# The last row tile of a quantised feed-forward layer: its hidden rows transposed on TensorE instead of by DMA

## The chip, the core and the metric

The kernel runs on one core of one Trainium2 chip. The metric is the device time of one execution in microseconds; the time before is the median of three runs. A profile of one further execution shows where that time goes.

## What is computed

Rows of `x` (2048 rows of 512) pass through two layers. In the first, each row is normalised and goes through one of four experts that its token id names. In the second, all rows go through a feed-forward layer whose inputs and weights are quantised; this is the part that the change touches:

```python
def activation_quant(x, num_bits=8):
    s = qp / jnp.clip(jnp.max(jnp.abs(xf), axis=-1, keepdims=True), EPS, None)
    return (jnp.clip(jnp.round(xf * s), qn, qp) / s).astype(x.dtype)
...
h = jax.nn.silu(bit_linear(x, w_gate)) * bit_linear(x, w_up)
h = rms_norm(h, ln_weight)
return bit_linear(h, w_down)
...
x = x + _L0_ffn_ref(_layernorm(x, axis=-1), L0_ffn_w_gate, L0_ffn_w_up, L0_ffn_w_down, L0_ffn_ln_weight)
```

`bit_linear` quantises its input per row: the row's largest absolute value gives a scale, and each value is multiplied by it and rounded to an integer of at most 127.

## The kernel before, in words

The second layer works on 16 tiles of 128 rows (`NT` = 16), tile u in `step(u, par)` of every engine, software-pipelined: an engine's step u holds pieces of tiles u-3 to u+2. Each engine has its instructions in a fixed, hand-written order, and semaphores join them; all run from `step(0)` to a last step in which only the last tile is left. A tile's path is:

- TensorE (PE), `gate_up`: four chunks c of 512 columns of the gate and the up product (line 888). ScalarE (ACT), `silu` (line 662), and VectorE (DVE), `hidden` (line 1254), make the chunk's hidden values `h`. GpSimd (POOL), `weigh` (line 496), multiplies them by the norm's weights into `hw`.
- ACT, `square`: the sum of squares, by half rows. DVE, `hidden_max` (line 1261): the largest absolute value of each half row (1024 columns), then `hidden_both`, `hidden_inv` and `hidden_factor` (lines 1270, 1275, 1282). The last waits for POOL's `h_scalars` (lines 505 and 507), the row's root of the mean square. From these comes the quantising factor (semaphore `v_f`).
- ACT, `tile_qi` (line 682): `hw` times the factor, written as int16, which rounds. DVE, `hidden_q` (line 1290): int16 cast to bf16, `qh`. The SP queue, `tile_qT` (line 400): a DMA transposes `qh` into `qT`. For the last tile (`halves`), these three go in two halves of 1024 columns, so that the first half's DMA can start ahead of the second's cast.
- PE, `down` (line 903): 16 matmuls of 512 columns with `qT` as the stationary operand. They stand in steps u+2 and u+3 of a tile u, in four parts, between the `gate_up` chunks of later tiles. DVE, `result` (line 1298): scale and add the residual. POOL, `scatter` (line 525): the rows go out by an indirect DMA. There are two buffers `res`, so `result(u)` waits until `scatter(u-2)` has landed (`out_ok`), and `scatter(u)` waits for the same semaphore.

At the end, once tile 15 has no later tile behind it, the order of PE is: the 16 matmuls of `down` of tile 14, then 14 matmuls whose results nobody reads (`KEEP_WARM`, line 917), then the 16 of `down` of tile 15. The pieces of `down` for that tile wait for the two halves of the DMA:

```python
if len(halves(u)) == 2 and part == 0:
    pe.wait_ge(qT_first, 16)
elif part == (NC // 2 if len(halves(u)) == 2 else 0):
    pe.wait_ge(qT_ok[par], 8 * (u - par) + 16)
```

POOL's step 15 ends with `scatter(12)`, and its step 16 begins with `h_scalars` of tile 15.

## Time and profile before

| | us |
|---|---|
| median of 3 runs | 345.69 |
| lowest and highest run | 344.44, 347.81 |
| the profiled execution, its own time | 344.62 |
| its span, first to last instruction | 342.9 |

Read it so: the span is what the trace covers; 1.7 us of the profiled execution's time lie around it. The rows further below have times counted from the span's start. In a view of waits, the text in brackets says how long the engine was idle before an instruction and which instruction's end released it. "PEclk" is the granted clock of TensorE, where 1.00 is the upper of its two levels (2.4 GHz) and 0.50 the lower (1.2 GHz).

### The profile page before, as it was taken

What the parts mean: (1) busy time and instruction counts of PE and PEld (TensorE: products, weight loads), DVE (VectorE), ACT (ScalarE), POOL (GpSimd) and SP (SyncE); (2) the same over time, 40 slices, a digit from 0 to 9 for tenths busy, and PEclk for the clock granted to TensorE, in tenths of its full rate; (3) what the DMA queues carried; (4) which work ended last, traced back from release to release, by engine and by line L of the source; (5) the groups of instructions that cost most, each with busy time, mean ns of one, the idle gap of its engine ahead of it and who ended that gap; (6) DMA issues with size and microseconds to landing.
All of it is one profiled execution on the core that took longest, in us unless ns stands there. A gap on an engine that the chain in (4) does not pass through costs nothing. (4 is left out here: it accounts for less than half of the span.)

```text
span 342.9 us, 5603 instructions
## 1 busy us (share of the span) xinstructions
PE 308.5 (90%) x1499; PEld 152.8 (45%) x1500; DVE 270.8 (79%) x579; ACT 215.5 (63%) x303; POOL 207.1 (60%) x276
## 2 busy tenths in 40 slices
PE   2595789999999999989979999999999999999873
PEld 2543445555544545544434444344444444444331
DVE  5849666679999999866778888898888898887730
ACT  3745668768557544333777776877768877677620
POOL 2342454653344355211777799799978999799841
PEclk9969899999999999999999999999999999999998
DMA  6898159808996466630042244642343442344360
GB/s 223 309 328 304 32 150 385 324 3 199 206 237 157 87 114 170 124 76 3 14 77 41 53 107 95 76 103 71 91 93 76 107 104 71 90 102 94 67 153 31
DMA packets 77709, 44.14 MB, mean 129 GB/s; under 512 B 68144, under 2 KB 68144, under 8 KB 77552
## 3 DMA queue, kind: packets, MB, share of 16 engines
q1 hardware_dynamic: 74880, 34.62, 41.7%
q0 software_dynamic: 2800, 9.18, 7.8%
q8 instruction: 13, 0.21, 0.2%
q14 instruction: 16, 0.13, 0.1%
HBM read 22.81 MB, written 4.19 MB: 79 GB/s over the span
## 5 line engine op out<-in xcount | busy, mean ns | idle before, releaser
L888 PE MATMUL psum<-WT,STAGE 128*128 128x512 bf16 x512 | 120.0, 379 | 1.9 <-DVE STAGE L1254 1.9
L496 POOL TENSOR_TENSOR STAGE<-STAGE 128x512 f32<-128x512 f32 x64 | 81.3, 1271 | 27.2 <-DVE STAGE L1254 26.8
L888 PEld LDWEIGHTS psum<-WT,STAGE 128*128 128x128 bf16 x512 | 49.9, 98 | 62.6 <-DVE STAGE L1254 2.9
L903 PE MATMUL psum<-WT,CT 128*128 128x512 bf16 x256 | 64.6, 379 | 5.2 <-DMA CT<-STAGE 5.2
L1254 DVE SCALAR_TENSOR_TENSOR STAGE<-psum,sx,STAGE 128x512 f32<-128x512 f32 x64 | 47.9, 748 | 14.9 <-ACT STAGE L662 9.2
L825 PE MATMUL psum<-CT,xT 128*128 x228 | 53.7, 386 | 2.6 <-issue 2.3
L825 PE MATMUL psum<-CT,hT 128*128 x228 | 52.3, 379 | 1.9 <-DVE CT L1077 1.6
L662 ACT ACTIVATE STAGE<-psum,sx 128x512 f32<-128x512 f32 x64 | 43.2, 675 | 14.5 <-PE psum L888 14.5
L682 ACT ACTIVATE STAGE<-STAGE,sh 128x2048 int16<-128x2048 f32 (+1 forms) x17 | 32.2, 1901 | 29.9 <-DVE sh L1282 29.9
L460 POOL TENSOR_TENSOR rx<-ve,half_neg 128x1 f32<-128x1 f32 x19 | 10.6, 556 | 59.2 <-DVE ve L1092 59.2
L903 PEld LDWEIGHTS psum<-WT,CT 128*128 128x128 bf16 x256 | 24.7, 98 | 36.4 <-DMA CT<-STAGE 7.2
L1261 DVE TENSOR_REDUCE sh<-STAGE 128x1 f32<-128x1024 f32 x32 | 38.6, 1206 | 0.3 <-POOL STAGE L496 0.3
L673 ACT ACTIVATE CT<-STAGE 128x1024 bf16<-128x1024 f32 x32 | 33.7, 1052 | 2.9 <-DVE STAGE L1254 2.4
L825 PEld LDWEIGHTS psum<-CT,xT 128*128 128x128 f16 x228 | 22.5, 99 | 28.0 <-issue 7.0
L825 PEld LDWEIGHTS psum<-CT,hT 128*128 128x128 f16 x228 | 22.3, 99 | 25.5 <-issue 2.9
L1306 DVE TENSOR_SCALAR w_tern<-STAGE 128x2048 bf16<-128x2048 int32 x12 | 29.7, 2472 | 0.0
L541 POOL TENSOR_SCALAR STAGE<-STAGE,wscale 128x2048 int32<-128x2048 f32 x12 | 24.6, 2053 | 1.2 <-DVE wscale L1345 1.2
L618 ACT ACTIVATE hT<-psum 128x512 f16<-128x512 f32 x19 | 11.3, 596 | 19.1 <-PE psum L816 19.1
L525 POOL DMA_INDIRECT out_dram<-CT,idx x16 | 17.0, 1063 | 10.5 <-DVE CT L1298 7.9
L1121 DVE SCALAR_TENSOR_TENSOR h_a<-psum,h_scale,g_a 128x512 f32<-128x512 f32 x19 | 14.1, 740 | 11.3 <-ACT g_a L585 11.3
L707 ACT ACTIVATE w_junk<-STAGE 128x2048 bf16<-128x2048 f32 x12 | 23.0, 1913 | 0.0
L610 ACT ACTIVATE xn<-X,nmr,rx 128x512 f32<-128x512 f32 x16 | 13.0, 813 | 14.9 <-POOL nmr L463 14.8
(154 smaller groups left out, 405.0 us busy)
## 6 DMA issues: line engine op xcount, KB each, us to landing
STAGE<-experts_dram SPq DMA_DIRECT2D x4, 1024.0 KB, 9.5
STAGE<-w_gate_dram SPq DMA_DIRECT2D x8, 512.0 KB, 9.7
STAGE<-w_up_dram SPq DMA_DIRECT2D x8, 512.0 KB, 9.3
STAGE<-w_down_dram SPq DMA_DIRECT2D x8, 512.0 KB, 4.7
STAGE<-ln_weight_dram SPq DMA_DIRECT2D x1, 1024.0 KB, 6.4
CT<-STAGE SPq DMA_TRANSPOSE x17, 4.2
X<-x_dram,idx POOLq DMA_INDIRECT x16, 5.5
STAGE<-STAGE SPq DMA_TRANSPOSE x16, 2.4
```

Source lines behind the costliest of these rows:

```text
L496: nc.gpsimd.tensor_tensor(hw[par][:, c * D:(c + 1) * D], h[:, c * D:(c + 1) * D], lnw[:, c * D:(c + 1) * D], ALU.mult).then_inc(hw_ok, 1)
L541: nc.gpsimd.tensor_scalar(w_chunk(c).bitcast(I32), w_chunk(c), col(wscale, c // WN), 0.0, ALU.mult, ALU.add).then_inc(w_int, 1)
L662: nc.scalar.activation(g_b[n % RING], gate_ps[pair(n)], ACT.Silu, scale=sx[:, par, 6:7]).then_inc(gs_ok, 1)
L673: nc.scalar.activation(junk, h[:, half * F // 2:(half + 1) * F // 2], ACT.Square, scale=float(F) ** -0.5 / ROOT_SCALE, accum_out=sh[:, par ...
L682: nc.scalar.activation(qi[:, cols], hw[par][:, cols], ACT.Copy, scale=sh[:, par, 12:13]).then_inc(qi_ok, 1)
L707: nc.scalar.activation(w_junk[:, :], w_chunk(c), ACT.Abs, accum_out=col(wsum, c)).then_inc(w_abs, 1)
L825: last = nc.tensor.matmul(ps, rows[:, part * KC + k, :], CT[:, bass.ds(off + (cpart * KC + k) * D, D)], start=(n == 1), stop=(n == 3 * KC))
L888: last = nc.tensor.matmul(ps[pair(n)].rearrange("p (c i) -> p c i", i=P), qxT[par][:, k, :], block_w[:, k, :, :], start=(k == 0), stop=(k ...
L903: last = nc.tensor.matmul(d_ps[par].rearrange("p (c i) -> p c i", i=P), qT[par][:, k, :], rows_w[:, k, :, :], start=(k == 0), stop=(k == F ...
L1254: nc.vector.scalar_tensor_tensor(h[:, c * D:(c + 1) * D], up_ps[pair(n)], sx[:, par, 7:8], g_b[n % RING], ALU.mult, ALU.mult).then_inc(hb_ ...
L1261: nc.vector.tensor_reduce(sh[:, par, 5 + half:6 + half], hw[par][:, half * F // 2:(half + 1) * F // 2], AXX, ALU.max, apply_absolute_value ...
L1306: nc.vector.tensor_scalar(w_tern[c % 2][:, :], w_chunk(c).bitcast(I32), 1.0, -1.0, ALU.min, ALU.max).then_inc(w_q, 1)
```

## The change

The last tile (tile 15) leaves the path of the others; tiles 0 to 14 keep theirs.

- Maximum (DVE): the first half row's maximum is taken ahead of the last `hidden` instead of behind it. The second half is taken in two pieces of 512 columns, `hidden_max_last`, each as soon as `weigh` has made it, with small combining steps between.
- Rounding (DVE, `hidden_q_last`): four instructions of 512 columns, each `hw` times the factor plus 1.5 x 2^23 in float32, which leaves the rounded integer in the low bits; they overwrite `h`. There is no int16 step on ACT and no cast to bf16.
- Transposing (PE, `last_transposes`): four groups of four 128x128 float32 transposes into four PSUM banks. They stand where the 14 unread matmuls stood, which are gone.
- Copy out of PSUM (`last_out`): the constant is taken off again and the result written as bf16 into `qT`, chunks 0 and 2 by ACT, chunks 1 and 3 by DVE. `down` of tile 15 waits for these instead of for a DMA. No DMA transpose is issued for this tile.
- POOL: `scatter(12)` moves from the end of step 15 into step 16, behind `h_scalars` and `h_steps` of tile 15. One memset of a 128x1 constant is added at the program's start.

The diff, without the lines that only rename a local variable from `last` to `done_by`:

```diff
--- before.py
+++ after.py
@@ -21,6 +21,7 @@
...
 ROOT_SCALE = QMAX / QUANT_EPS
+ROUND = 1.5 * 2.0**23
@@ -80,6 +81,7 @@
...
         half_neg = sb("half_neg", [P, 1], F32)
+        round_neg = sb("round_neg", [P, 1], F32)
         warm = sb("warm", [P, 1], F32)
@@ -275,7 +277,12 @@
...
         qT_ok = [sem(f"qT_ok{i}") for i in range(2)]
-        qT_first = sem("qT_first")
+        hm_part = sem("hm_part")
+        last_q = sem("last_q")
+        last_t = sem("last_t")
+        last_act = sem("last_act")
+        last_dve = sem("last_dve")
+        round_ok = sem("round_ok")
         d_ok = sem("d_ok")
@@ -334,7 +341,7 @@
...
-        KEEP_WARM = 14
+        LAST_PS = [bank[b] for b in (5, 7, 2, 3)]
@@ -350,12 +357,9 @@
...
-        def halves(u):
...
-            if u == NT - 1:
-                return [(i, slice(i * F // 2, (i + 1) * F // 2), slice(i * FK // 2, (i + 1) * FK // 2)) for i in range(2)]
-            return [(0, slice(0, F), slice(0, FK))]
+        def last(u):
...
+            return u == NT - 1
@@ -393,12 +397,7 @@
...
                     sp.wait_ge(y_ok, NS)
-                for i, cols, chunks in halves(u):
-                    if i:
-                        sp.wait_ge(q_ok, u + 1 + i)
-                    first_half = len(halves(u)) == 2 and i == 0
-                    sp.dma_start_transpose(out=qT[par][:, chunks, :], in_=qh[:, cols]).then_inc(
-                        qT_first if first_half else qT_ok[par], 16)
+                sp.dma_start_transpose(out=qT[par], in_=qh).then_inc(qT_ok[par], 16)
@@ -417,7 +416,7 @@
...
                     tile_qxT(u + 1, 1 - par)
-                if live(u - 1):
+                if live(u - 1) and not last(u - 1):
                     tile_qT(u - 1, 1 - par)
@@ -432,6 +431,7 @@
...
             nc.gpsimd.memset(half_neg[:, :], -0.5).then_inc(consts, 1)
+            nc.gpsimd.memset(round_neg[:, :], -ROUND).then_inc(round_ok, 1)
             nc.gpsimd.iota(tpos_i, [[1, CPP]], base=0, channel_multiplier=CPP).then_inc(consts, 1)
@@ -550,6 +550,8 @@
...
                     h_steps(u - 1, 1 - par)
+                if live(u - 1) and last(u - 1):
+                    scatter(u - 4, par)
                 if live(u):
@@ -558,7 +560,7 @@
...
                     weigh(u, par, 3)
-                if live(u - 3):
+                if live(u - 3) and not last(u):
                     scatter(u - 3, 1 - par)
@@ -678,8 +680,16 @@
...
                     act.wait_ge(q_ok, u)
-                for _, cols, _ in halves(u):
-                    nc.scalar.activation(qi[:, cols], hw[par][:, cols], ACT.Copy, scale=sh[:, par, 12:13]).then_inc(qi_ok, 1)
+                nc.scalar.activation(qi, hw[par], ACT.Copy, scale=sh[:, par, 12:13]).then_inc(qi_ok, 1)
...
+            def last_out(c):
...
+                act.wait_ge(round_ok, 1)
+                act.wait_ge(last_t, c + 1)
+                act.wait_ge(d_ok, NT - 2)
+                nc.scalar.activation(qT[(NT - 1) % 2][:, c * KC:(c + 1) * KC, :], LAST_PS[c].rearrange("p (k t) -> p k t", k=KC),
+                                     ACT.Identity, bias=round_neg[:, :]).then_inc(last_act, 1)
@@ -719,7 +729,7 @@
...
                     silu(u, par, 1)
-                if live(u - 1):
+                if live(u - 1) and not last(u - 1):
                     tile_qi(u - 1, 1 - par)
@@ -731,6 +741,8 @@
...
                 step(u, u % 2)
+            last_out(0)
+            last_out(2)
@@ -885,25 +897,38 @@
...
-                if len(halves(u)) == 2 and part == 0:
-                    pe.wait_ge(qT_first, 16)
-                elif part == (NC // 2 if len(halves(u)) == 2 else 0):
+                if last(u):
+                    if part % 2 == 0:
+                        pe.wait_ge(last_act, part // 2 + 1)
+                    else:
+                        pe.wait_ge(last_dve, part // 2 + 1)
+                elif part == 0:
                     pe.wait_ge(qT_ok[par], 8 * (u - par) + 16)
...
+            def last_transposes(c):
...
+                pe.wait_ge(last_q, c + 1)
+                pe.wait_ge(hb_ok, NC * NT)
+                for k in range(KC):
+                    a = (c * KC + k) * P
+                    done_by = nc.tensor.transpose(LAST_PS[c][:, k * P:(k + 1) * P], h[:, a:a + P], ident)
+                done_by.then_inc(last_t, 1)
@@ -911,11 +936,8 @@
...
                 if u == NT + 1:
...
-                    pe.wait_ge(hb_ok, NC * NT)
-                    for _ in range(KEEP_WARM):
-                        last = nc.tensor.matmul(y_ps[0], qT[1 - par][:, 0, :], WT[:, down0:down0 + D], start=True, stop=True)
-                    last.then_inc(kept_warm, 1)
+                    for c in range(NC):
+                        last_transposes(c)
                 for c in range(1, NC):
@@ -1261,6 +1283,42 @@
...
+            def hidden_max_last(u, par, c):
...
+                dve.wait_ge(hw_ok, NC * u + c + 1)
+                to = {2: 6, 3: 9}[c]
+                nc.vector.tensor_reduce(sh[:, par, to:to + 1], hw[par][:, c * D:(c + 1) * D],
+                                        AXX, ALU.max, apply_absolute_value=True).then_inc(hm_ok, 1)
...
+            def hidden_all_last(u, par):
+                s = sh[:, par, :]
+                hidden_max_last(u, par, 2)
+                dve.wait_ge(hm_ok, 2 * (u + 1))
+                nc.vector.tensor_tensor(s[:, 4:5], s[:, 5:6], s[:, 6:7], ALU.max).then_inc(hm_part, 1)
+                hidden_max_last(u, par, 3)
+                dve.wait_ge(hm_ok, 2 * (u + 1) + 1)
+                dve.wait_ge(hm_part, 1)
+                dve.wait_ge(p_a, u - 1)
+                nc.vector.tensor_tensor(s[:, 7:8], s[:, 4:5], s[:, 9:10], ALU.max).then_inc(v_m, 1)
...
+            def hidden_q_last(u, par):
...
+                dve.wait_ge(v_f, u + 1)
+                dve.wait_ge(sq_ok, 2 * (u + 1))
+                for c in range(NC):
+                    cols = slice(c * D, (c + 1) * D)
+                    nc.vector.tensor_scalar(h[:, cols], hw[par][:, cols], sh[:, par, 12:13], ROUND,
+                                            ALU.mult, ALU.add).then_inc(last_q, 1)
...
+            def last_out(c):
...
+                dve.wait_ge(last_t, c + 1)
+                dve.wait_ge(d_ok, NT - 2)
+                nc.vector.tensor_scalar(qT[(NT - 1) % 2][:, c * KC:(c + 1) * KC, :],
+                                        LAST_PS[c].rearrange("p (k t) -> p k t", k=KC),
+                                        -ROUND, None, ALU.add).then_inc(last_dve, 1)
...
             def hidden_both(u, par):
@@ -1282,12 +1340,11 @@
...
             def hidden_q(u, par):
-                for i, cols, _ in halves(u):
-                    dve.wait_ge(qi_ok, u + 1 + i)
-                    if past(u, 1) and i == 0:
...
-                        dve.wait_ge(qT_ok[1 - par], 8 * (u + par))
-                    nc.vector.tensor_copy(qh[:, cols], qi[:, cols]).then_inc(q_ok, 1)
+                dve.wait_ge(qi_ok, u + 1)
+                if past(u, 1):
...
+                    dve.wait_ge(qT_ok[1 - par], 8 * (u + par))
+                nc.vector.tensor_copy(qh, qi).then_inc(q_ok, 1)
@@ -1364,24 +1421,31 @@
...
                     tile_stats(u + 2, par)
-                if live(u - 1):
+                if live(u - 1) and not last(u - 1):
                     hidden_max(u - 1, 1 - par, 1)
...
                     tile_qx(u + 1, 1 - par)
-                if live(u - 1):
+                if live(u - 1) and last(u - 1):
+                    hidden_all_last(u - 1, 1 - par)
+                elif live(u - 1):
                     hidden_both(u - 1, 1 - par)
...
                     hidden_factor(u - 1, 1 - par)
+                if live(u - 1) and last(u - 1):
+                    hidden_q_last(u - 1, 1 - par)
                 if live(u):
...
                     result(u - 3, 1 - par)
-                if live(u - 1):
+                if live(u - 1) and last(u - 1):
+                    last_out(1)
+                    last_out(3)
+                elif live(u - 1):
                     hidden_q(u - 1, 1 - par)
@@ -1391,7 +1455,10 @@
...
                     tile_inv(u + 2, par)
-                if live(u):
+                if live(u) and last(u):
+                    hidden_max(u, par, 0)
+                    hidden(u, par, 3)
+                elif live(u):
                     hidden(u, par, 3)
                     hidden_max(u, par, 0)
                 if live(u + 2):
```

On PE, at the end of the program, behind the last `gate_up` (line 888). Before (`qT_ok0` is the DMA of tile 14; `qT_first` and `qT_ok1` are the halves of tile 15):

```order
994 L903 MATMUL psum<-WT,CT 128x512 [waits res_ok,qT_ok0]
995 L903 MATMUL psum<-WT,CT 128x512 x15
996 L917 MATMUL psum<-WT,CT 128x512 [waits hb_ok]
997 L917 MATMUL psum<-WT,CT 128x512 x13
998 L903 MATMUL psum<-WT,CT 128x512 [waits res_ok,qT_first]
999 L903 MATMUL psum<-WT,CT 128x512 x7
1000 L903 MATMUL psum<-WT,CT 128x512 [waits qT_ok1]
1001 L903 MATMUL psum<-WT,CT 128x512 x7
```

Now (line 918 is `down`, line 930 a transpose; `last_q` comes from DVE's rounding, `last_act` and `last_dve` from the copies):

```order
994 L918 MATMUL psum<-WT,CT 128x512 [waits res_ok,qT_ok0]
995 L918 MATMUL psum<-WT,CT 128x512 x15
996 L930 MATMUL psum<-ident,STAGE 128x128 [waits hb_ok,last_q]
997 L930 MATMUL psum<-ident,STAGE 128x128 x3
998 L930 MATMUL psum<-ident,STAGE 128x128 [waits hb_ok,last_q]
...
1003 L930 MATMUL psum<-ident,STAGE 128x128 x3
1004 L918 MATMUL psum<-WT,CT 128x512 [waits res_ok,last_act]
1005 L918 MATMUL psum<-WT,CT 128x512 x3
1006 L918 MATMUL psum<-WT,CT 128x512 [waits last_dve]
```

The 14 unread matmuls have given their place to 16 transposes, and the transposes of all four chunks stand ahead of the first matmul of `down` of tile 15.

On DVE, from the last but one `hidden` to the end. Before (line 1254 `hidden`, 1261 `hidden_max`, 1282 the factor, 1298 `result`, 1290 the cast):

```order
561 L1254 SCALAR_TENSOR_TENSOR STAGE<-psum,sx,STAGE 128x512 [waits sq_ok,hw_ok,gu_ok,gs_ok] x2
562 L1261 TENSOR_REDUCE sh<-STAGE 128x1 [waits v_m,hw_ok] x2
563 L1270 TENSOR_TENSOR sh<-sh 128x1 [waits p_a,hm_ok]
564 L1275 RECIPROCAL sh<-sh 128x1 [waits v_m]
565 L1282 TENSOR_SCALAR sh<-sh 128x1 [waits p_r,v_i]
566 L1298 SCALAR_TENSOR_TENSOR CT<-psum,sh,X 128x512 [waits out_ok1,p_d,d_ok]
567 L1290 CAST STAGE<-STAGE 128x1024 [waits qT_ok0,qi_ok]
568 L1290 CAST STAGE<-STAGE 128x1024 [waits qi_ok]
569 L1298 SCALAR_TENSOR_TENSOR CT<-psum,sh,X 128x512 [waits out_ok0,p_d,d_ok]
570 L1298 SCALAR_TENSOR_TENSOR CT<-psum,sh,X 128x512 [waits out_ok1,p_d,d_ok]
```

Now (line 1276 `hidden`, 1283 and 1290 the maxima, 1340 the factor, 1311 the rounding, 1355 `result`, 1318 the copy out of PSUM):

```order
562 L1283 TENSOR_REDUCE sh<-STAGE 128x1 [waits v_m,hw_ok]
563 L1276 SCALAR_TENSOR_TENSOR STAGE<-psum,sx,STAGE 128x512 [waits sq_ok,hw_ok,gu_ok,gs_ok]
564 L1290 TENSOR_REDUCE sh<-STAGE 128x1 [waits hw_ok]
...
566 L1290 TENSOR_REDUCE sh<-STAGE 128x1 [waits hw_ok]
...
569 L1340 TENSOR_SCALAR sh<-sh 128x1 [waits p_r,v_i]
570 L1311 TENSOR_SCALAR STAGE<-STAGE,sh 128x512 [waits sq_ok,v_f]
571 L1311 TENSOR_SCALAR STAGE<-STAGE,sh 128x512 x3
572 L1355 SCALAR_TENSOR_TENSOR CT<-psum,sh,X 128x512 [waits out_ok1,p_d,d_ok]
573 L1318 TENSOR_SCALAR CT<-psum 128x512 [waits d_ok,last_t] x2
574 L1355 SCALAR_TENSOR_TENSOR CT<-psum,sh,X 128x512 [waits out_ok0,p_d,d_ok]
575 L1355 SCALAR_TENSOR_TENSOR CT<-psum,sh,X 128x512 [waits out_ok1,p_d,d_ok]
```

The `result` of tile 13 now stands behind the four rounding instructions, and that of tile 14 behind the two copies out of PSUM.

On POOL, the last rows. Before (line 496 `weigh`, 505 and 507 `h_scalars`, 514 and 518 `h_steps`, 525 `scatter`):

```order
242 L496 TENSOR_TENSOR STAGE<-STAGE 128x512 [waits qi_ok,hb_ok] x2
243 L525 DMA out_dram<-CT,idx 2048x512 [waits res_ok,out_ok0]
244 L505 TENSOR_SCALAR sh<-sh 128x1 [waits v_f,sq_ok]
245 L507 TENSOR_TENSOR sh<-sh,half_neg 128x1 [waits p_v]
246 L514 TENSOR_SCALAR sh<-sh 128x1 [waits p_r,v_m]
247 L518 TENSOR_SCALAR sh<-sh,wq 128x1 [waits res_ok,p_a]
248 L525 DMA out_dram<-CT,idx 2048x512 [waits res_ok,out_ok1]
```

Now:

```order
243 L496 TENSOR_TENSOR STAGE<-STAGE 128x512 [waits qi_ok,hb_ok] x2
244 L505 TENSOR_SCALAR sh<-sh 128x1 [waits v_f,sq_ok]
245 L507 TENSOR_TENSOR sh<-sh,half_neg 128x1 [waits p_v]
246 L514 TENSOR_SCALAR sh<-sh 128x1 [waits p_r,v_m]
247 L518 TENSOR_SCALAR sh<-sh,wq 128x1 [waits res_ok,p_a]
248 L525 DMA out_dram<-CT,idx 2048x512 [waits res_ok,out_ok0]
249 L525 DMA out_dram<-CT,idx 2048x512 [waits res_ok,out_ok1]
```

`scatter(12)` now stands directly ahead of `scatter(13)`, behind an instruction (line 518) that waits for `result(13)`.

## Rows read from the trace of the kernel before

**Rows 1.** Chain of waits that ended last, from 322 us (start us, us, what).

```profile
327.00 1.15 ACT STAGE L682
...
328.64 4.60 DMA CT<-STAGE
...
333.29 3.64 PE psum L903 x16
...
336.95 0.76 DVE CT L1298
...
338.26 1.18 POOLq L61
```

**Rows 2.** Timeline of PE, 318 us to the end (start us, us, what, [idle before]).

```profile
324.76 3.63 PE L903 MATMUL psum<-WT,CT 128*128 128x512 bf16 x16 [0.87 <-DMA CT<-STAGE]
328.44 2.97 PE L917 MATMUL psum<-WT,CT 128*128 128x512 bf16 x13
```

**Rows 3.** Timeline of DVE, 317 us to the end.

```profile
322.26 0.75 DVE L1254 SCALAR_TENSOR_TENSOR STAGE<-psum,sx,STAGE 128x512 f32<-128x512 f32 x1 [1.16 <-ACT STAGE L662]
...
324.39 1.22 DVE L1261 TENSOR_REDUCE sh<-STAGE 128x1 f32<-128x1024 f32 x1 [0.26 <-POOL STAGE L496]
...
326.76 0.21 DVE L1282 TENSOR_SCALAR sh<-sh 128x1 f32<-128x1 f32 x1 [0.75 <-POOL sh L507]
326.89 0.75 DVE L1298 SCALAR_TENSOR_TENSOR CT<-psum,sh,X 128x512 f32<-128x512 f32 x1
```

**Rows 4.** Timeline of POOL, 300 us to the end.

```profile
323.09 1.27 POOL L496 TENSOR_TENSOR STAGE<-STAGE 128x512 f32<-128x512 f32 x1 [0.63 <-DVE STAGE L1254]
324.52 1.07 POOL L525 DMA_INDIRECT out_dram<-CT,idx  x1 [0.17 <-issue]
...
326.07 0.58 POOL L507 TENSOR_TENSOR sh<-sh,half_neg 128x1 f32<-128x1 f32 x1
...
328.54 1.07 POOL L525 DMA_INDIRECT out_dram<-CT,idx  x1 [0.44 <-issue]
...
338.48 0.96 POOL L525 DMA_INDIRECT out_dram<-CT,idx  x1 [6.25 <-DVE CT L1298]
```

**Rows 5.** Busy time in stretches (us; per engine busy us and instructions; PEclk; DMA).

```profile
core 0: us, PE busy (x) PEld busy (x) DVE busy (x) ACT busy (x) POOL busy (x), PEclk, DMA share, GB/s
...
331.40:333.30 1.90, 0.02 (x2) 0.02 (x2) 0.00 (x0) 0.00 (x0) 0.82 (x1) 1.00 1.12 262
...
336.90:339.90 3.00, 0.01 (x1) 0.00 (x0) 0.75 (x1) 0.00 (x0) 0.96 (x1) 1.00 0.00 0
339.90:342.90 3.00, 0.00 (x0) 0.00 (x0) 0.00 (x0) 0.00 (x0) 0.00 (x0) 0.54 0.23 87
```

**Rows 6.** Groups of PE, 9 to 11 us (busy, mean ns; idle).

```profile
L758 PE MATMUL psum<-ident,STAGE 128*128 128x128 f32 x11 | 2.6, 421 | 0.0
```

**Rows 7.** Groups of PE, 12.2 to 13 us.

```profile
L758 PE MATMUL psum<-ident,STAGE 128*128 128x128 f32 x4 | 0.7, 298 | 0.0
```

**Rows 8.** Timeline of PE, 11 to 25 us.

```profile
16.64 1.97 PE L758 MATMUL psum<-ident,STAGE 128*128 128x128 f32 x8 [3.66 <-DVE CT L1077]
18.41 4.46 PE L774 MATMUL psum<-WT 128*128 128x512 f16 x10
```

**Rows 9.** Timeline of PE, 60 to 70 us.

```profile
64.04 0.60 PE L805 MATMUL psum<-ident,xn 128*128 128x128 f32 x4
```

**Rows 10.** Timeline of PE, 32.5 to 33.7 us.

```profile
32.59 1.04 PE L758 MATMUL psum<-ident,STAGE 128*128 128x128 f32 x8
```

**Rows 11.** Line 1306 (durations ns min/median/max).

```profile
L1306 DVE TENSOR_SCALAR w_tern<-STAGE x12: 1217/2731/2827, 75.1 to 147.0; 128x2048 bf16<-128x2048 int32 x12
```

**Rows 12.** Groups by shape, whole span.

```profile
L594 ACT ACTIVATE CT<-psum,scales 128x512 f16<-128x512 f32 x16 | 9.9, 688 | 2.2 <-DVE scales L979 2.2
...
L434 POOL MEMSET half_neg<- 128x1 f32 x1 | 0.1, 99 | 0.3 <-POOLq L1425 0.3
```

**Rows 13.** Line 525, the scatter of results: issue to landing.

```profile
DMA to landing us min/median/max: 2.7/2.8/4.7
```

**Rows 14.** Line 400, DMA transposes of the quantised hidden rows.

```profile
DMA to landing us min/median/max: 4.1/4.2/5.5
```

32 lines of the change are left out of this document (16 added, 16 removed).

## The prediction

> **What bounds the kernel now.** I read the chain of waits that ended last first, from its end backwards, then the timelines of the engines beside it. In the chain [rows 1] the reader is to see one straight line with no second branch: ACT's first int16 half of the last tile at 327.00, a DMA transpose that lands after 4.60 us, 16 matmuls at 333.29 that take 3.64, the last `result` at 336.95, POOL's last scatter. All of it works on tile 15 alone, so what is taken out of this line comes off the time, until another wait ends later. In PE's timeline [rows 2] the 16 matmuls of tile 14 start at 324.76, and the unread matmuls follow them. A matmul in such a row costs (3.63 - 0.38) / 15 = 0.217 us, with 0.38 for the last one's own duration: 2.97 us for 13 recorded ones says the same, (2.97 - 0.38) / 12 = 0.216. So PE is through with tile 14 at 324.76 + 16 x 0.217 = 328.23 and does nothing of use until 333.29. These 5.06 us are what the change can reach; the rest of the program it leaves alone.
>
> **Part 1, factor and scatter.** The largest value of the first half row (1.2 us) moves into DVE's idle 1.16 us ahead of the last `hidden` at 322.26 [rows 3]: up to 0.05 us later there, which I count as nothing. The last piece is half of the 1.22 us of the row at 324.39, so it ends at 325.0 instead of 325.61, and the inverse, two small steps of about 0.2 us each (0.21 for line 1282), is there at 325.4. `scatter(12)` held POOL from 324.36, where `weigh` ends (323.09 + 1.27), to 325.59 [rows 4]; behind it came the root, 0.58 us at 326.07. With the scatter gone from there the root starts 1.23 us earlier, at 324.84, and ends at 325.42. Factor: 325.53 instead of 326.76. But that 1.2 us is not a gain: the next thing that needs it, the first transpose, stands on PE behind tile 14's matmuls, which end at 328.23 whatever DVE does.
>
> **Part 2, rounding on DVE.** Four instructions of 512 float32 columns, SBUF to SBUF. No row shows this form. From below, the same kind of instruction on 2048 columns of another 4-byte type (line 1306) took 1.22 us at its fastest, which is 0.31 for 512; its median is 2.73, or 0.68 [rows 11]. From above, 0.75 for a `result` of 512 columns that also reads PSUM [rows 3]. I take 0.33, near the fastest row, since POOL, whose `weigh` is over by then, leaves DVE more to itself than in most of the program. The four end at 325.75 + 4 x 0.33 = 327.1; with 0.75 at 328.8. PE wants the first at 328.23 and the fourth twelve transposes later. Even at 0.75 both are there (326.5 and 328.8 against 329.55). So this part costs PE nothing at either end of the range. The Trainium skill ("VectorE: DVE Perf Modes", section "The perf-mode tier table") gives float32 `tensor_scalar` in SBUF two elements a cycle, 1227 ns for 2048; the fastest row of line 1306 agrees, and by it the sum is the one with 0.33.
>
> **Part 3, transposes on PE.** Eight float32 transposes take 1.04 us, four take 0.60 [rows 9, 10]: (1.04 - 0.60) / 4 = 0.11 each. Sixteen hold PE for 1.76 us, 328.23 to 329.99.
>
> **Part 4, copies out of PSUM.** Group 0 is done at 328.23 + 0.60 = 328.83. ACT's copy of 512 columns with a scale or bias per row takes 0.69 [rows 12], to 329.55; DVE's is bounded by 0.75. PE is with the transposes until 329.99, so the first copy is hidden by 0.4 us. Group 1 ends at 329.27, its copy at 330.05, and `down` wants it at 330.9; group 3 ends at 330.15, DVE's copy of it by 330.95, wanted at 332.6. Bounds: 0 to 0.3 us of waits, should both engines start late; I take 0.
>
> **Part 5, `down` and the way out.** It starts at 330.0 instead of 333.29, 3.3 us earlier, and takes the same 3.64 us: last matmul at 333.65, `result` at 333.68. Before, the last scatter began 1.53 us behind `result` (338.48 against 336.95) [rows 1, 4], so now at 335.2, and what follows it is fixed.
>
> What now waits are the scatters. `result(13)` stands behind the rounding on DVE and ends at 327.1 + 0.75 = 327.8 (bound: 329.5). The scatter came 0.90 us behind its end before (326.89 + 0.75 = 327.64, then 328.54). So `scatter(12)` goes at 328.7, four microseconds later than before, and `scatter(13)` 1.2 later, at 329.9; at the bound 330.4 and 331.6. Landing takes 2.8 us in the median, 2.7 to 4.7 in all [rows 13]. `result(15)` needs the buffer of `scatter(13)`: free at 332.7, before 333.68. With the slow rounding it is free at 334.4, and the end comes 0.7 later. `result(14)` needs that of `scatter(12)`, at 331.5, and `scatter(14)` then holds POOL to about 334.4, ahead of 335.2.
>
> **Part 6, the start.** One memset of 0.10 us [rows 12] stands on POOL ahead of constants that DVE waits for: 0 to 0.1 us lost, I take 0.03.
>
> Sum: 3.29 - 0.03 = 3.3 us off the profiled execution's 344.62 (span 342.9 and 1.7 around it): 341.3. The median of the runs shown, 345.69, is 1.07 above that execution, and nothing in the change touches where such spread comes from, so the forecast in the measure of the median is 345.69 - 3.3 = 342.4. That is 0.95% less, just short of the 1% that a measurement of this kernel can about tell from no change.
>
> **Rivals.**
>
> A. The scatters end last. For it: `scatter(12)` and `scatter(13)` are now issued back to back, and both `result(14)` and `result(15)` depend on their landing. Against it: the median landing leaves 0.9 us to spare. With rounding at 0.75 the gain is 3.3 - 0.7 = 2.6 us. With the longest landing, 4.7, `scatter(13)` frees its buffer at 329.9 + 4.7 = 334.6 instead of 333.68, and the gain is 2.3 us. The one that took 4.7 was issued at 328.54 beside the DMA transposes, which are gone now. Time: about 343.3.
>
> B. The removed DMA was longer in the timed runs than in the profiled one. Landings of these transposes range to 5.5 us against 4.6 in the chain [rows 14], and PE waited for nothing else. Then 0.9 us more goes: 4.2, time 341.5. Against it: the second half's wait is already in the 4.6, and the median is 4.2.
>
> C. Slower: the clock falls under the transposes. The unread matmuls kept PE fed between tile 14 and tile 15; now PE has 1.76 us of transposes there. If such instructions did not hold the clock and it fell at 328.23, transposes would go at (18.41 - 16.64) / 8 = 0.22 instead of 0.11, 1.8 us more, and matmuls of 512 columns at 4.46 / 10 = 0.45 at most instead of 0.217 [rows 8], 3.7 us more for 16. Then it is 5.5 - 3.3 = 2.2 us slower than before, 347.9. It decides if the fall comes before about 330.5; later than that, less than the whole gain is given back. Against it: with no matmul at all the granted clock stayed at 1.00 from 331.40 to 333.30, and for 3 us behind the last matmul; only from 339.90 on is it down, to a mean of 0.54 [rows 5]. A gap of 1.8 us is shorter than both, even if transposes count as nothing. And they seem to count: between 9 and 11 us, with only float32 transposes running, one took 421 ns, as at the lower level; at 12.2 us one took 298 [rows 6, 7], near the 0.60 - 3 x 0.11 = 0.27 us of one at the upper level [rows 9] (the PEclk column shows nothing of this rise, so durations decide). The Trainium skill says otherwise ("TensorE: Matmul & The Clock Gate", section "Part 4: PE-mode transpose"): a transpose doesn't count as PE-busy the same way and does not bring the full clock. Taken alone that rule would speak for this rival; the trace does not agree with it for these float32 transposes.
>
> D. The copies or the rounding gate PE, because both engines pay more than bounded here. It would take over 0.4 us on the first copy, or rounding above 0.9 an instruction, to show at all; 0.3 to 0.6 us less gain, 342.8. I hold it together with A.
>
> **How the numbers follow.** Forecast 0.55, A with D 0.25, B 0.14, C 0.06. Predicted time 342.4. The range must hold A at 343.3 and B at 341.5 and the spread of the runs themselves: they lie 1.2 below and 2.1 above their median. Below: 341.5 - 0.9 = 340.6. Above: 343.3 + 1.5 = 344.8, which leaves out C and the outer half of the spread. Faster by over 1% needs a time under 342.2: nearly all of B, somewhat under half of the forecast, none of A: 0.39. Slower by over 1% is most unlikely, since C alone comes to 0.6%; with spread 0.03. The rest, 0.58, is within 1%.
>
> **What would show it.** In the profile after: a first transpose directly behind the sixteenth matmul of tile 14, near 328.2; sixteen transposes in 1.8 us; `down` of tile 15 near 330.0 with no idle time ahead of it named after ACT or DVE; rounding instructions of 0.3 to 0.4 us; the last `result` near 333.7, released by PE and not by a scatter's landing; PEclk 1.00 up to there. The forecast is wrong in its reasons if the factor's 1.2 us shows up as gain, if `result(15)` is released by the DMA of `scatter(13)` (A), or if transposes take 0.22 us each (C). It is wrong in size if the tail behind the last `result` is no longer the 1.53 us and what follows.

## The result and the profile after

| | before | changed |
|---|---|---|
| median, us | 345.03 (5 runs) | 341.38 (5 runs) |
| lowest and highest, us | 344.44, 347.81 | 341.18, 342.33 |
| profiled execution: time, span, us | 344.62, 342.9 | 341.18, 339.5 |

The ratio is 0.989, with a 95% interval of 0.9852 to 0.9929: about 1.1% faster, 2.4 to 5.1 us, which lies on either side of the 1% bound. The two runs added to the kernel before brought its median from 345.69 to 345.03.

PE at the end of the changed kernel (timeline; start us, us, what, idle before). It answers to [rows 2] and the chain's PE row in [rows 1]:

```profile
324.54 3.63 PE L918 MATMUL psum<-WT,CT 128*128 128x512 bf16 x16 [0.49 <-DMA CT<-STAGE]
328.00 1.91 PE L930 MATMUL psum<-ident,STAGE 128*128 128x128 f32 x16
329.75 3.62 PE L918 MATMUL psum<-WT,CT 128*128 128x512 bf16 x16
```

Tile 14's `down` starts at 324.54, 0.22 us earlier than before; that start is upstream of all that the change touches, and in the ten other kernels below it lies anywhere from 324.23 to 325.79. So I count from it, in every trace, and call it D; "at D + 3.46" means 3.46 us after it. Sixteen transposes begin at D + 3.46 and the last `down` at 329.75, D + 5.21, where it was at D + 8.53 (333.29 - 324.76). No idle time is named ahead of either: PE now works without a break from D to the end of its last matmul.

DVE in the same stretch, answering to [rows 3]:

```profile
323.79 0.74 DVE L1297 TENSOR_TENSOR sh<-sh 128x1 f32<-128x1 f32 x1
...
325.27 0.16 DVE L1302 TENSOR_TENSOR sh<-sh 128x1 f32<-128x1 f32 x1
...
325.67 0.21 DVE L1340 TENSOR_SCALAR sh<-sh 128x1 f32<-128x1 f32 x1
325.92 1.67 DVE L1311 TENSOR_SCALAR STAGE<-STAGE,sh 128x512 f32<-128x512 f32 x4
327.51 0.74 DVE L1355 SCALAR_TENSOR_TENSOR CT<-psum,sh,X 128x512 f32<-128x512 f32 x1
329.07 0.69 DVE L1318 TENSOR_SCALAR CT<-psum 128x512 bf16<-128x512 f32 x1 [0.82 <-PE psum L930]
...
332.26 0.75 DVE L1355 SCALAR_TENSOR_TENSOR CT<-psum,sh,X 128x512 f32<-128x512 f32 x1 [1.62 <-DMA out_dram<-CT,idx]
333.40 0.75 DVE L1355 SCALAR_TENSOR_TENSOR CT<-psum,sh,X 128x512 f32<-128x512 f32 x1 [0.39 <-PE psum L918]
```

The factor is at D + 1.13 (before D + 2.00). The four rounding instructions take 1.67 us together, the last `result` follows PE's last matmul at 333.40. But look at the one before it, `result(14)` at 332.26: DVE had been idle for 1.62 us and was released by a landing, that of `scatter(12)`. Here is POOL, answering to [rows 4]:

```profile
323.24 1.27 POOL L496 TENSOR_TENSOR STAGE<-STAGE 128x512 f32<-128x512 f32 x1 [1.01 <-DVE STAGE L1276]
...
324.99 0.58 POOL L507 TENSOR_TENSOR sh<-sh,half_neg 128x1 f32<-128x1 f32 x1
...
329.15 1.08 POOL L525 DMA_INDIRECT out_dram<-CT,idx  x1 [0.44 <-issue]
330.54 0.96 POOL L525 DMA_INDIRECT out_dram<-CT,idx  x1 [0.30 <-issue]
333.79 0.95 POOL L525 DMA_INDIRECT out_dram<-CT,idx  x1 [2.29 <-DVE CT L1355]
335.05 0.96 POOL L525 DMA_INDIRECT out_dram<-CT,idx  x1 [0.30 <-issue]
```

`scatter(14)` holds POOL from 333.79 to 334.74, and the last one follows at 335.05, without a wait for anything but the queue. Had it waited for its `result` alone, it would have begun 1.53 us behind 333.40, at 334.93. So the chain that ended last no longer runs over PE (chain of waits, changed kernel; start us, us, what):

```profile
325.92 0.07 DVE STAGE L1311
...
327.60 0.67 DVE CT L1355
...
329.15 2.99 DMA out_dram<-CT,idx
...
332.26 0.76 DVE CT L1355
...
333.79 0.41 POOL out_dram L525
...
334.71 1.30 POOLq L62
```

It runs over the rounding, `result(13)` (327.60), the landing of `scatter(12)` (2.99 us), `result(14)`, and POOL's queue. It ends 0.12 us after PE's line would have (335.05 against 334.93). ACT's first copy out of PSUM is hidden, as the timeline of ACT shows:

```profile
328.69 0.69 ACT L691 ACTIVATE CT<-psum,round_neg 128x512 bf16<-128x512 f32 x1 [4.24 <-issue]
```

It ends at 329.38, 0.37 us before PE wants it.

From D to the start of the last scatter it was 338.48 - 324.76 = 13.72 us and is 335.05 - 324.54 = 10.51 us: 3.21 us gained in the part that the change touches. What follows the last scatter to the end of the span is 4.42 and 4.45 us.

### The profile page after: what moved, and what is told of

It reads as the page before. It is cut to its first block, busy times and chain, and to the rows that moved or that the text cites. A ratio compares the mean times of both kernels' runs of the same rounds, so it can differ in the third digit from the quotient of the medians.

```text
span 339.5 us, 5618 instructions
## 1 busy us (share of the span) xinstructions
PE 307.0 (90%) x1502; PEld 153.2 (45%) x1502; DVE 273.8 (81%) x585; ACT 214.6 (63%) x303; POOL 207.2 (61%) x277
## 4 chain that ended last, share of the span: by engine, by line
PE 55%; DVE 23%; issue 11%; ACT 5%; DMA 4%; POOL 1%; DVEq 1%; POOLq 0%; SPq 0%; ACTq 0%
PE psum L900 21%; PE psum L837 17%; PE psum L918 10%; DVE w_tern L1363 4%; DVE STAGE L1276 3%; ACT STAGE L683 2%; PE psum L770 2%; DVE st L1106 2%; PE psum L786 2%; PE psum L828 2%; DMA STAGE<-experts_dram 2%; DMA CT<-STAGE 2%; DVE h_a L1143 2%; DVE xT L1120 1%; DVE CT L1099 1%
## 5 line engine op out<-in xcount | busy, mean ns | idle before, releaser
L683 ACT ACTIVATE STAGE<-STAGE,sh 128x2048 int16<-128x2048 f32 x15 | 30.0, 2002 | 27.3 <-DVE sh L1340 27.3
L1283 DVE TENSOR_REDUCE sh<-STAGE 128x1 f32<-128x1024 f32 x31 | 37.4, 1205 | 0.0
L675 ACT ACTIVATE CT<-STAGE 128x1024 bf16<-128x1024 f32 x32 | 33.7, 1052 | 3.1 <-DVE STAGE L1276 2.8
L587 ACT ACTIVATE g_a<-psum,z_scale 128x512 f32<-128x512 f32 x19 | 13.0, 685 | 14.8 <-PE psum L837 13.6
```

Of the source, the lines that this page charges most:

```text
L675: nc.scalar.activation(junk, h[:, half * F // 2:(half + 1) * F // 2], ACT.Square, scale=float(F) ** -0.5 / ROOT_SCALE, accum_out=sh[:, par ...
L683: nc.scalar.activation(qi, hw[par], ACT.Copy, scale=sh[:, par, 12:13]).then_inc(qi_ok, 1)
L1283: nc.vector.tensor_reduce(sh[:, par, 5 + half:6 + half], hw[par][:, half * F // 2:(half + 1) * F // 2], AXX, ALU.max, apply_absolute_value ...
```

## The experiments

The time of one execution varies by a per cent from run to run, more than most of what is asked here. So each kernel is read twice: its ratio to the kernel before, and the stretch from D to the start of its last scatter in its trace. The ten experiments were timed in three sets on three chips, each set beside its own runs of the kernel before (medians 345.57, 345.38 and 344.34 us), so their times compare by the ratios and not by the medians.

| kernel | D | factor at D + | last `down` at D + | last scatter at D + | ratio to before (95%) |
|---|---|---|---|---|---|
| before | 324.76 | 2.00 | 8.53 | 13.72 | |
| changed | 324.54 | 1.13 | 5.21 | 10.51 | 0.989 (0.9852 to 0.9929) |
| scatter(12) back | 324.95 | 2.02 | 5.21 | 10.40 | 0.9887 (0.9848 to 0.9926) |
| scatter and maxima back | 325.66 | 2.03 | 5.21 | 10.40 | 0.9853 (0.9813 to 0.9892) |
| early factor, DMA kept | 324.23 | 1.12 | 7.15 and 10.13 | 13.60 | 0.9978 (0.9948 to 1.0009) |
| the same, scatters held | 324.81 | 0.78 | 6.49 | 13.12 | 0.9982 (0.9961 to 1.0004) |
| rounding twice | 325.07 | 0.79 | 5.21 | 12.11 | 0.9896 (0.9854 to 0.9939) |
| reordered scatters | 325.01 | 0.78 | 5.21 | 10.39 | 0.9894 (0.9864 to 0.9923) |
| before, no unread matmuls | 325.79 | 2.01 | 8.51 | 15.90 | 1.0036 (1.0009 to 1.0063) |
| 64 transposes | 324.79 | 0.78 | 10.45 | 15.64 | 1.0046 (1.002 to 1.0072) |
| bf16 transposes | 325.07 | 1.51 | 5.17 | 10.35 | 0.9887 (0.9857 to 0.9917) |
| bf16, pieces shared | 325.04 | 0.97 | 4.53 | 9.73 | 0.9884 (0.9856 to 0.9912) |

D is a good zero for what PE's queue sets, and a poor one for the factor. The factor follows the last `weigh` of tile 15 (the row at 323.24 above), which starts 1.30 us ahead of D in the changed kernel and in the one with the early factor, 1.45 and 1.47 in the two bf16 ones, and 1.63 to 1.67 in the other eight. Counted from that `weigh`, the factor starts 3.66 to 3.68 us later in the four kernels where `scatter(12)` stands ahead of `h_scalars`, and 2.42 to 2.44 in seven of the other eight (2.96 in the first bf16 one). So the factor's lead is 1.24 us, where the column against D shows anything from 0.87 to 1.25.

**Is the earlier factor part of the gain?** First, `scatter(12)` goes back where it was:

```diff
-                if live(u - 1) and last(u - 1):
-                    scatter(u - 4, par)
...
-                if live(u - 3) and not last(u):
+                if live(u - 3):
                     scatter(u - 3, 1 - par)
```

> The changed kernel, but POOL issues scatter(12) at the end of its step 15 again, ahead of h_scalars of tile 15. My theory: the factor comes 1.2 us later (near 326.9 instead of 325.67), the rounding ends near 328.8, still before PE wants its fourth piece (329.3), so down of tile 15 starts at 329.75 as before and the last result stays at 333.4. result(14) no longer waits for a landing, and the last scatter follows its result alone: 334.9 instead of 335.05. Time within 0.2 us of the changed kernel's. Rival, the earlier factor is part of the gain: 1.2 us slower than the changed kernel.

The factor, the transposes and the last `down` in its trace:

```profile
326.97 0.21 DVE L1338 TENSOR_SCALAR sh<-sh 128x1 f32<-128x1 f32 x1 [1.28 <-POOL sh L507]
...
328.42 1.91 PE L928 MATMUL psum<-ident,STAGE 128*128 128x128 f32 x16
...
330.16 3.62 PE L916 MATMUL psum<-WT,CT 128*128 128x512 bf16 x16
```

The factor is 0.9 us later against D (1.23 against the last `weigh`), and the last `down` starts at D + 5.21 to the hundredth as in the changed kernel. The last scatter is 0.11 us sooner: it follows its `result` alone, as PE's line would have it. The theory holds, the rival falls. With the scatter back and the maxima still in pieces, the factor is 3.66 us behind the last `weigh`, and 3.67 before: the earlier maxima gain nothing without the scatter's move.

Then the maxima too:

```diff
-                if live(u - 1) and last(u - 1):
-                    hidden_all_last(u - 1, 1 - par)
-                elif live(u - 1):
+                if live(u - 1):
                     hidden_both(u - 1, 1 - par)
...
-                if live(u) and last(u):
-                    hidden_max(u, par, 0)
-                    hidden(u, par, 3)
-                elif live(u):
+                if live(u):
                     hidden(u, par, 3)
                     hidden_max(u, par, 0)
```

> The changed kernel with two parts undone: scatter(12) back at the end of POOL's step 15, and the maxima as before, in two half rows behind the last hidden. What is left is the rounding, the transposes on TensorE and the copies. My theory: these alone make the whole gain; the factor comes near 327.0, the time is within 0.2 us of the changed kernel's, some 3.3 us under the kernel before. Rival, the earlier maximum and root carry part of it: 1.2 us less gain.

The same again: D + 5.21 and D + 10.40. Its ratio, 0.9853, lies below the changed kernel's, with intervals that overlap, so the time does not tell them apart. Rounding, transposes and copies make the whole gain alone; the other two parts of the change are worth nothing in this place.

**What would those two parts have given on the old path?** The kernel before gets them, and nothing else:

```diff
+                if live(u - 1) and is_last(u - 1):
+                    hidden_all_last(u - 1, 1 - par)
...
+                if live(u - 1) and is_last(u - 1):
+                    scatter(u - 4, par)
...
-                if live(u - 3):
+                if live(u - 3) and not is_last(u):
                     scatter(u - 3, 1 - par)
```

> The kernel before with only the other two parts of the change: scatter(12) moved behind h_steps of tile 15 and the maxima in pieces; int16, cast and DMA transposes stay. My theory: on this path the factor is in the chain that ends last, so its 1.2 us counts in full here: the int16 step starts near 325.8, the last result near 335.8, the time 1.2 us under the kernel before. Rival, the DMA or the scatters set the end: nothing gained, 0 to 0.2 us.

My theory fell. The factor is indeed early, but the tail gained 0.12 us counted from D, and 0.48 counted from the last `weigh` (337.83 - 322.92 = 14.91 against 338.48 - 323.09 = 15.39), instead of 1.2. The factor and the two halves of the last `down` (timeline):

```profile
325.35 0.21 DVE L1307 TENSOR_SCALAR sh<-sh 128x1 f32<-128x1 f32 x1
...
331.38 1.90 PE L910 MATMUL psum<-WT,CT 128*128 128x512 bf16 x8 [0.51 <-DMA CT<-STAGE]
...
334.36 1.90 PE L910 MATMUL psum<-WT,CT 128*128 128x512 bf16 x8 [1.08 <-DMA CT<-STAGE]
```

Before, the sixteen ran in one go; here eight start at 331.38, the other eight only at 334.36. The chain of waits of this kernel says why, in one row:

```profile
328.52 5.80 DMA CT<-STAGE
```

The second half's DMA transpose took 5.80 us. (The 4.60 of the chain before [rows 1] is the first half's; the view of DMA issues puts the second half there at 4.1, and the first half here at 4.1.) Between 327.1 and 329.5 POOL had issued `scatter(12)` and `scatter(13)` beside it; they landed after 4.6 and 5.7 us, against a median of 2.8. To tell whether the scatters slow the transpose, both are held until it has landed:

```diff
                 if live(u - 1) and is_last(u - 1):
+                    pool.wait_ge(qT_ok[1 - par], 8 * (u - 1 - (1 - par)) + 16)
                     scatter(u - 4, par)
```

> The run with the early factor and the DMA kept gained 0.1 us in its tail instead of 1.2: the second half's DMA transpose took 5.8 us beside scatter(12) and scatter(13). Here both scatters are held until that transpose has landed. My theory, the scatters' packets slow the transpose: it lands after 4.1 to 4.3 us again and the last matmul of the last down ends 10.5 to 10.9 us after the start of tile 14's down (12.2 in the kernel before, 12.0 with the early factor). The scatters come later for it, so the last result waits for scatter(13)'s landing and the time is no better than with the early factor. Rival, the transpose is slow for another reason (the two halves beside each other): 5.5 us or more again.

```profile
331.30 3.62 PE L911 MATMUL psum<-WT,CT 128*128 128x512 bf16 x16
332.19 1.07 POOL L530 DMA_INDIRECT out_dram<-CT,idx  x1 [5.25 <-DMA CT<-STAGE]
```

The view of DMA issues from 326 to 330 us has both halves in one row (number of issues, median us to landing):

```profile
CT<-STAGE SPq DMA_TRANSPOSE x2, 3.2
```

Now the sixteen matmuls run in one go from D + 6.49, and end at D + 10.1 instead of at D + 12.0. The second half was down before 332.19, where the landing released POOL, at most 3.7 us after its cast ended at 328.49. So the scatters did slow the transpose, from 3.2 to 5.8 us, and over half of the factor's lead was lost to them. The two halves beside each other, the rival, don't: here they overlap as well. The gain on PE is larger than I expected (D + 10.1 against 10.5 to 10.9), but most of it did not reach the end: the last `result` waited for the landing of `scatter(13)`, the last scatter is 0.48 us sooner than with the early factor alone (0.15 counted from the last `weigh`), and the ratios of the two are alike.

Two things are left open here. In the kernel before, both halves also ran beside scatters, and took 4.6 and 4.1 us. And with the scatters held PE no longer waits for the DMA at all: no idle time stands in its row at 331.30, since the 14 unread matmuls (14 x 0.217 us behind D + 3.47) keep it until D + 6.5. How near the old path could come to D + 5.21 with the scatters held and fewer unread matmuls, no run tells.

**Which line ends last in the changed kernel?** The rounding is issued twice, the second time into spare buffers:

```diff
+                for c in range(NC):
+                    cols = slice(c * D, (c + 1) * D)
+                    nc.vector.tensor_scalar([g_b[0], g_b[1], g_b[2], xc][c], hw[par][:, cols], sh[:, par, 12:13], ROUND,
+                                            ALU.mult, ALU.add).then_inc(spare_ok, 1)
```

> The changed kernel with the four rounding instructions issued twice, the second time into spare buffers; the output is the same. They cost DVE 1.65 us more, behind what PE needs and ahead of result(13). If PE's line (transposes, down, last result) alone sets the end: 0 to 0.2 us more. My theory, that the line from the rounding over result(13), scatter(12), its landing, result(14) and scatter(14) ends within 0.2 us of PE's: scatter(12) goes near 330.8, result(14) near 333.7, result(15) stands behind it on DVE, the last scatter near 336.4; the time 1.2 to 1.6 us over the changed kernel's.

```profile
327.70 1.67 DVE L1316 TENSOR_SCALAR STAGE<-STAGE,sh 128x512 f32<-128x512 f32 x4
...
329.29 0.74 DVE L1360 SCALAR_TENSOR_TENSOR CT<-psum,sh,X 128x512 f32<-128x512 f32 x1
...
330.28 3.62 PE L919 MATMUL psum<-WT,CT 128*128 128x512 bf16 x16
...
334.39 1.52 DVE L1360 SCALAR_TENSOR_TENSOR CT<-psum,sh,X 128x512 f32<-128x512 f32 x2 [3.16 <-DMA out_dram<-CT,idx]
335.92 0.95 POOL L526 DMA_INDIRECT out_dram<-CT,idx  x1 [2.65 <-DVE CT L1360]
337.18 0.96 POOL L526 DMA_INDIRECT out_dram<-CT,idx  x1 [0.30 <-issue]
```

The second four hold DVE for another 1.59 us, 327.70 to 329.29. PE's line doesn't notice: `down` at D + 5.21. The last scatter comes at D + 12.11, 1.60 us later than in the changed kernel. So a delay on DVE that PE never sees goes to the end, over `result(13)` and the scatters: both `result(14)` and `result(15)` stand in the row at 334.39, behind a landing. That it looks like the whole 1.59 is luck: the factor came 0.34 us earlier against D than in the changed kernel (0.79 against 1.13), and from the start of `scatter(12)` to that of `result(14)` it took 3.46 us instead of 3.11. In the trace of the changed kernel the scatters' line ends 0.12 us behind PE's. With the factor at D + 0.79 and the 3.11 us it would have ended some 0.2 us ahead of it, an estimate from these rows. The two lines lie within some 0.3 us of each other, and either can end last. The ratio (0.9896 beside 0.989) shows nothing of the delay.

The counter-test takes the scatters' line out of the way:

```diff
+                    result(u - 3, 1 - par)
                     hidden_q_last(u - 1, 1 - par)
...
+                    result(u - 2, par)
                     last_out(1)
                     last_out(3)
...
                     h_scalars(u - 1, 1 - par)
+                if live(u - 1) and last(u - 1):
+                    scatter(u - 4, par)
```

> The changed kernel with the scatters' line taken out of the way: result(13) ahead of the rounding on DVE, scatter(12) between h_scalars and h_steps of tile 15 on POOL, result(14) ahead of the copies out of PSUM. Nothing on PE changes. My theory: PE's line ends only 0.13 us before the scatters' line in the changed kernel, so 0.1 to 0.2 us is all that this gives: last scatter at 334.9, not to be told from the changed kernel by time. Rival, the scatters' line is the bound: more than 0.5 us faster.

0.12 us in the tail (D + 10.39), nothing in time (0.9894 beside 0.989). As expected, PE's line is right behind: here the last `result` is released by PE.

**Does the clock fall under transposes?** Two kernels. First the kernel before without its unread matmuls:

```diff
-                    for _ in range(KEEP_WARM):
-                        last = nc.tensor.matmul(y_ps[0], qT[1 - par][:, 0, :], WT[:, down0:down0 + D], start=True, stop=True)
-                    last.then_inc(kept_warm, 1)
```

> The kernel before without its 14 unread matmuls, so that PE is idle from 328.2 to 333.3. In the kernel before the clock stayed up for 3 us after the last matmul and then fell. My theory: it falls here near 331.3 to 331.9, the 16 matmuls of the last down take about 0.43 us each instead of 0.217, and the time is about 3.4 us longer. Rival, a gap of 5 us is harmless there: no difference.

```profile
334.30 5.83 PE L903 MATMUL psum<-WT,CT 128*128 128x512 bf16 x16 [4.88 <-DMA CT<-STAGE]
```

```profile
core 0: us, PE busy (x) PEld busy (x) DVE busy (x) ACT busy (x) POOL busy (x), PEclk, DMA share, GB/s
...
330.00:331.00 1.00, 0.00 (x0) 0.00 (x0) 0.73 (x2) 0.24 (x1) 0.65 (x1) 1.00 0.09 20
...
332.00:333.00 1.00, 0.00 (x0) 0.00 (x0) 0.00 (x0) 0.00 (x0) 0.69 (x1) 0.50 1.01 249
...
337.00:338.00 1.00, 1.00 (x4) 0.30 (x2) 0.00 (x0) 0.00 (x0) 0.00 (x0) 0.50 0.00 0
338.00:339.00 1.00, 1.00 (x4) 0.40 (x3) 0.00 (x0) 0.00 (x0) 0.00 (x0) 0.61 0.00 0
339.00:340.00 1.00, 1.00 (x6) 0.29 (x3) 0.00 (x0) 0.00 (x0) 0.00 (x0) 1.00 0.00 0
```

(The second fence is busy time by stretch; the columns are named in its first row.) After 4.88 us without a matmul the last `down` takes 5.83 us instead of 3.63. The granted clock was 1.00 at 330, 0.50 (the 1.2 GHz level) from 332, and came back between 338 and 339 (a mean of 0.61 there puts it near 338.8), so not all sixteen were slow: 2.2 us lost, not the 3.4 that I expected.

Second, the changed kernel with 64 transposes instead of 16 (the first 48 are overwritten):

```diff
+                    for _ in range(3):
+                        for c in range(NC):
+                            for k in range(KC):
+                                a = (c * KC + k) * P
+                                nc.tensor.transpose(LAST_PS[c][:, k * P:(k + 1) * P], h[:, a:a + P], ident)
```

> The changed kernel with 64 float32 transposes instead of 16 ahead of the last down; the first 48 write the same banks and are overwritten. PE has nothing but such transposes for 7.0 us. If they hold the clock (what the first microseconds of the kernel before suggest): 0.11 us each to the end, granted clock 1.00, 48 x 0.11 = 5.3 us longer than the changed kernel. Rival, the rule that they don't count as busy: the clock falls some 3 us in, the later ones take 0.22 us each and the last down 0.43 a matmul, 5.3 + 4 + 3.4, some 12 us longer.

Groups of PE from 328.2 us on (busy us, mean ns of one), and two stretches:

```profile
L945 PE MATMUL psum<-ident,STAGE 128*128 128x128 f32 x48 | 5.4, 273 | 0.0
L918 PE MATMUL psum<-WT,CT 128*128 128x512 bf16 x18 | 4.2, 379 | 0.0
L930 PE MATMUL psum<-ident,STAGE 128*128 128x128 f32 x16 | 1.9, 272 | 0.0
```

```profile
333.00:334.00 1.00, 1.00 (x12) 1.00 (x10) 0.00 (x0) 0.00 (x0) 0.00 (x0) 1.00 0.00 0
...
337.00:338.00 1.00, 1.00 (x6) 0.46 (x5) 0.00 (x0) 0.00 (x0) 0.43 (x1) 1.00 0.00 0
```

For 7.0 us PE did nothing but float32 transposes, longer than the pause that brought the clock down above, and the granted clock stayed at 1.00. Each took 272 to 273 ns to the end, the matmuls behind them 379 in the mean. The last `down` starts 5.24 us later than in the changed kernel: 48 x 0.109. These transposes hold the clock, in this case. The Trainium skill ("TensorE: Matmul & The Clock Gate", section "Part 4: PE-mode transpose") says that transposes don't count as PE-busy the same way; by that rule the clock would have fallen here, and it did not. What that page measured are bf16 transposes, and no run here keeps PE on those for longer than 1.1 us.

**Can PE's own line be made shorter?** PE is the bound now, beside the scatters, so its transposes should cost less. With the reordered scatters, DVE rounds to int16 and casts to bf16 piece by piece, and TensorE transposes bf16:

```diff
+                    nc.vector.tensor_scalar(qi[:, cols], hw[par][:, cols], sh[:, par, 12:13], None,
+                                            ALU.mult).then_inc(last_i, 1)
+                    dve.wait_ge(last_i, c + 1)
+                    nc.vector.tensor_copy(qh[:, cols], qi[:, cols]).then_inc(last_q, 1)
```

> The order of the run above, and less work for PE: DVE rounds to int16 and casts to bf16 piece by piece, TensorE transposes bf16 instead of float32, the copies take nothing off. If a bf16 transpose takes half of a float32 one (0.055 against 0.11), PE is through with them 0.9 us earlier; the first copy out of PSUM (0.6 us behind the first group) then gates down at about 329.0 instead of 329.75. Theory, PE's line is the bound: 0.7 to 0.9 us faster than the changed kernel. Rival, rounding on DVE (4 x 0.65 us from 325.9, the fourth piece at 328.6) or the landings gate instead: 0 to 0.4 us.

```profile
326.58 0.21 DVE L1343 TENSOR_SCALAR sh<-sh 128x1 f32<-128x1 f32 x1
...
330.00 0.40 PE L930 MATMUL psum<-w_junk,STAGE 128*128 128x128 bf16 x4 [0.37 <-DVE STAGE L1316]
...
330.24 3.62 PE L917 MATMUL psum<-WT,CT 128*128 128x512 bf16 x16
```

The rival was right. The factor came late, since I had also put `result(13)` ahead of the last maximum, and a piece cost 0.8 us; PE waited 0.37 us for the fourth and kept 0.04 us of what it saved (`down` at D + 5.17).

Then with the pieces made sooner, ACT doing two of the four int16 steps, and both `result`s moved behind them:

```diff
+                    for c in (2, 3):
+                        cols = slice(c * D, (c + 1) * D)
+                        nc.scalar.activation(qi[:, cols], hw[1 - par][:, cols], ACT.Copy,
+                                             scale=sh[:, 1 - par, 12:13]).then_inc(qi_ok, 1)
```

> bf16 transposes again, but the pieces made sooner: DVE rounds pieces 0 and 1 to int16, ACT pieces 2 and 3 beside it, DVE casts all four; result(13) behind them, result(14) behind the copies out of PSUM. Counted from the start of tile 14's down: pieces ready by 4.0, sixteen transposes without a wait from 3.47, the last down at about 4.5 instead of 5.2 us, the last scatter at 9.8 instead of 10.4 to 10.5. Time 0.6 to 0.7 us under the changed kernel's. Rival, PE is held by the pieces as in the run before, or bf16 transposes take as long as float32 ones: 10.4 again.

```profile
325.04 3.63 PE L924 MATMUL psum<-WT,CT 128*128 128x512 bf16 x16 [0.66 <-DMA CT<-STAGE]
...
328.50 1.06 PE L937 MATMUL psum<-w_junk,STAGE 128*128 128x128 bf16 x16
...
329.57 3.63 PE L924 MATMUL psum<-WT,CT 128*128 128x512 bf16 x16
...
334.77 0.96 POOL L525 DMA_INDIRECT out_dram<-CT,idx  x1 [2.35 <-DVE CT L1367]
```

Sixteen bf16 transposes take 1.06 us instead of 1.91, the last `down` starts at D + 4.53 and the last scatter at D + 9.73, as expected to 0.1 us. That is 0.78 us less than in the changed kernel. By time it isn't told from it: the ratios are 0.9884 and 0.989, with intervals that overlap, so the 0.6 to 0.7 us that I expected there are not shown. By its trace it is the shortest tail of all twelve.

## Why the prediction was right

**PE's line** was the heart of the sum and held to 0.03 us: `down` at D + 5.21 where the prediction had 330.0 - 324.76 = 5.24, transposes 0.11 us each, `down` 3.62. The gain on it is 3.32 us against 3.29.

**The factor's lead is no gain.** Shown by the two kernels that undo it: D + 5.21 in all. The lead itself was put at 1.23 us and is 1.24, counted from the last `weigh`. What the prediction did not say, and what I got wrong in an experiment, is that on the old path most of this lead would have been lost to the DMA.

**Rounding** was put at 0.33 us an instruction and is 0.41 (four in 1.67, each 0.48 by itself), inside its bounds of 0.31 to 0.75, and hidden from PE as said. **The copies** cost nothing, as said.

**The way out** was the tightest call. The prediction had `scatter(12)` at 328.7 and `scatter(14)` busy to about 334.4, "ahead of 335.2", which is D + 3.94 and D + 9.64; they came at D + 4.61 and D + 10.20, and with 0.3 us between two scatters POOL reached the last one at 335.05, 0.12 us later than PE's line alone would have. By the prediction's own rows that 334.4 should have been 331.5 + 1.53 + 0.96 = 334.0. Against this the line was 0.96 us late: the rounding began 0.39 us later against D and took 0.27 us more, and `result(14)` started 3.11 us behind `scatter(12)` where 2.8 was put. That the end still fell within 0.12 us of PE's line was narrow, and in part luck. So the scatters did end last in this trace, as in rival A, but for 0.1 us and not the 0.7 to 1.0 that I gave it, and in others they need not (see the kernel with the rounding twice). The wait fell on `result(14)`; `result(15)` was released by PE. The last scatter at D + 10.51 stands against the forecast's 335.2 - 324.76 = 10.44.

**The clock**, rival C, stayed up, and the 64 transposes show with how much to spare.

**The time**, 341.38 against 342.4 (range 340.6 to 344.8), is 1.0 us lower. The step that carries this is the last of the sum, where the median of three runs, 345.69, was taken as the base: with two more runs it is 345.03. That is 0.66 of the 1.02 us; the other 0.35 is a larger gain, 3.65 instead of 3.3. The profiled execution's own time falls from 344.62 to 341.18, 3.44, and the sum had 341.3 there. Of these 3.44, the tail has 3.21 and the earlier D 0.22, which is variation upstream and no gain. The rest of the difference between the medians (3.65) is run-to-run variation upstream, or rival B, a DMA that is often slower in the timed runs than in the profiled one. No run tells these apart, since timed runs leave no trace, but the granted clock of each execution gives a hint. Of the 53 executions of the kernel before that were timed beside the experiments, five had a mean granted clock of 0.970 and took 346.9 to 347.7 us. Of the 45 of kernels that transpose on TensorE, none went below 0.975. In the kernel without unread matmuls, whose clock fell ahead of the last `down`, four of ten had 0.965 to 0.970. So in some executions of the kernel before the clock may fall in that wait; this is argued and not shown. Of the chances, "within 1%" (0.58) and "faster" (0.39) are not separated by an interval that spans 0.7 to 1.5%.

## What to carry to other kernels

When the last tile of a pipeline has nothing behind it, its latency counts in full, and a DMA of 4 us can be worth replacing by work on an engine that would be idle anyway. Count what is left engine by engine, in its queue order, and from a point upstream that the change does not touch: that turned a 1% effect under 1% of noise into one that can be read to 0.1 us, as long as the line in question hangs on that point (here the factor's line did not, and against D it swam by 0.4 us). And look at what the freed path now runs beside: one step behind PE's line stood the output scatters, and any further delay on DVE went straight to the end.
